# Transformer block on one core: modulation ahead of the first scores, late loads behind the first turning, variances on POOL, W1's shift in steps 0 and 2

## Chip, core and metric

The kernel runs on one NeuronCore of one Trainium2 chip. The metric is device time in microseconds of that core; all times here are in us unless marked ns. The engines are TensorE (PE in the profile, PEld for its weight loads), VectorE (DVE), ScalarE (ACT), GpSimd (POOL) and SyncE (SP), which here only issues DMAs.

## What is computed

One transformer block with adaptive layer norm, for 32 sequences of 128 tokens, 144 features, 16 heads of 9 features, in float32:

```python
mod = silu(c) @ Wa + ba                       # [32, 6*144]
sh_msa, sc_msa, g_msa, sh_mlp, sc_mlp, g_mlp = split(mod, 6, axis=1)
x = x + g_msa[:, None] * attn(ln(x) * (1 + sc_msa[:, None]) + sh_msa[:, None], Wq, Wk, Wv, Wp, bp)  # causal
x = x + g_mlp[:, None] * mlp(ln(x) * (1 + sc_mlp[:, None]) + sh_mlp[:, None], W1, b1, W2, b2)       # 144 -> 576 -> 144
```

## The kernel before

The kernel is written engine by engine: each engine has its own program, in a fixed order, and the engines meet only at semaphores. An instruction waits at its place in its engine's queue, and all behind it on that engine waits with it. x stays in SBUF for the whole run (`xr`).

Attention is a software pipeline over the 32 sequences. `step(i, u, behind, more)` exists once per engine; in step b an engine works on several sequences at once: the scores of sequence b, the QKV products of sequence b+2 (`front_qkv`), the transposes of sequence b+3 (`front_x`), the normalisation of sequence b+4, the scores by key of b-1, the weighting with values of b-2 (`weigh`), the context and projection of b-3. `behind` counts the steps since the first, up to 4, `more` those left. Steps 0 to 7 and the last ones are written out, the rest is a loop. After attention the MLP runs over pairs of sequences.

For a sequence the chain is: normalised x (`tn`), its last 16 columns repeated by POOL, transposed on PE, scaled by the modulation on ACT (`zh`, `zrest`) and DVE (`zl`), and multiplied by the split weights Wq, Wk, Wv (PE, `front_qkv`, lines 1123 to 1129). ACT copies Q and K to bfloat16 (`evacuate_high`, line 613, into `stack`), DVE makes what the rounding lost (`residuals`, lines 846 and 850), POOL splits it (`split`), SP turns `stack` by a DMA transpose into `qkT` (`turn`, line 298). PE adds the mask (line 1145) and the scores by query (line 1157); DVE takes maxima (line 860); POOL splits them, PE transposes them, ACT copies them, and SP places them into `qkT` (`place_maxima`, line 288); then PE makes the scores by key (line 1184) and ACT the exponentials (line 639).

The shift of the modulation is folded into the weights: PE multiplies shift by weight (`times_weights`, lines 1102 and 1103, for Wq, Wk, Wv ahead of step 0 and for W1 in two halves), and DVE places the result in rows of `wqkv_rest` and `w1_rest`, with a lost part (lines 915, 917 and `place_shift2`, lines 960, 962).

Statistics of layer norm are taken by DVE for all 32 sequences in four groups (2, 6, 8 and 16 sequences, as x is loaded): `first_statistics`, then `variance`, a square root on ACT (`deviation`), and `inverse_deviation` on DVE. The square root and the exponential need different tables on ACT, so a table load (line 709) stands behind the last square root.

The second modulation (for the MLP) and the gates are made on PE between the transposes of sequence 2 and the masks of step 0. W1 is rounded to a high part by POOL (lines 474, 475), then a low part by POOL (line 481), then DVE subtracts in the tail (line 950). `keep_busy` issues bfloat16 matmuls on PE whose result nobody reads.

## Time and profile before

| | |
|---|---|
| median of 3 runs | 303.02 (303.01 to 305.76) |
| profiled execution | 303.17 |
| its span, first to last instruction | 301.2 |
| busy share: PE, DVE, ACT, POOL | 93%, 73%, 75%, 66% |
| mean granted PE clock over the span | 0.977 |

An execution's time is the span and what lies around it, 1.97 us here. Matmuls are pipelined: the duration of one row contains its latency, so the distance from one row's start to the next tells how fast they follow. A row of the listing in order of time gives start, duration, engine, line, operation, tiles, shapes and count; in brackets the engine's idle time before it and what ended it. SPq is SP's DMA queue.

### The profile page before, as it was taken

What the parts mean: (1) busy time and instruction counts of PE and PEld (TensorE: products, weight loads), DVE (VectorE), ACT (ScalarE), POOL (GpSimd) and SP (SyncE); (2) the same over time, 40 slices, a digit from 0 to 9 for tenths busy, and PEclk for the clock granted to TensorE, in tenths of its full rate; (3) what the DMA queues carried; (4) which work ended last, traced back from release to release, by engine and by line L of the source; (5) the groups of instructions that cost most, each with busy time, mean ns of one, the idle gap of its engine ahead of it and who ended that gap; (6) DMA issues with size and microseconds to landing.
All of it is one profiled execution on the core that took longest, in us unless ns stands there. A gap on an engine that the chain in (4) does not pass through costs nothing.

```text
span 301.2 us, 11839 instructions
## 1 busy us (share of the span) xinstructions
PE 280.5 (93%) x3584; PEld 226.3 (75%) x3584; DVE 218.9 (73%) x632; ACT 226.4 (75%) x612; POOL 198.0 (66%) x492
## 2 busy tenths in 40 slices
PE   5898989999998999999999997887899999999995
PEld 3455557777776777777777775665799999999995
DVE  7789678898987988989888897985385535445340
ACT  5253578999998999999999996756857667575753
POOL 7434188999998999999999898876634232323221
PEclk9996599999999999999999999999999999999999
DMA  3995348758759456475665674731113223231322
GB/s 81 275 213 111 71 82 93 138 98 124 120 101 143 86 108 129 91 137 102 113 123 96 133 104 87 102 73 15 32 41 68 52 53 65 43 74 39 76 42 59
DMA packets 88243, 28.56 MB, mean 95 GB/s; under 512 B 70048, under 2 KB 87891, under 8 KB 88212
## 3 DMA queue, kind: packets, MB, share of 16 engines
q1 hardware_dynamic: 88212, 28.17, 50.6%
q8 instruction: 16, 0.26, 0.4%
q14 instruction: 15, 0.12, 0.1%
HBM read 8.73 MB, written 2.40 MB: 37 GB/s over the span
## 4 chain that ended last, share of the span: by engine, by line
PE 58%; DVE 12%; issue 9%; POOL 9%; ACT 6%; DMA 3%; POOLq 1%; SPq 1%; ACTq 1%; DVEq 0%
PE bank L1347 13%; PE bank L1203 6%; PE bank L1330 3%; PE bank L1332 3%; PE bank L1333 3%; PE bank L1331 3%; PE bank L1145 3%; PE bank L1184 3%; ACT stack L613 3%; PE bank L1228 3%; POOL P L449 3%; DVE mx L860 2%; DMA qkT<-stack 2%; ACT P L639 2%; PE bank L1157 2%
## 5 line engine op out<-in xcount | busy, mean ns | idle before, releaser
L860 DVE TENSOR_REDUCE mx<-bank 128x4 f32<-128x512 f32 x128 | 82.1, 683 | 9.5 <-PE bank L1157 9.5
L639 ACT ACTIVATE P<-bank 128x512 f32<-128x512 f32 x128 | 72.6, 593 | 11.0 <-PE bank L1184 10.9
L449 POOL TENSOR_SCALAR_AFFINE_SELECT P<-P 128x512 f32<-128x512 f32 x128 | 78.6, 637 | 3.0 <-ACT P L639 2.9
L733 ACT ACTIVATE hT<-bank,b1c 128x256 f32<-128x256 f32 (+1 forms) x80 | 36.3, 474 | 27.5 <-PE bank L1333 27.5
L1347 PE MATMUL bank<-w,hT 128*128 128x144 f32 (+1 forms) x320 | 41.9, 286 | 0.0
L613 ACT CAST stack<-bank 128x432 bf16<-128x432 f32 x64 | 30.6, 532 | 14.9 <-PE bank L1129 14.1
L1347 PEld LDWEIGHTS bank<-w,hT 128*128 128x128 f32 (+1 forms) x320 | 40.2, 190 | 0.0
L412 POOL COPY tn<-tn 128x32 f32<-128x32 f32 x64 | 13.7, 214 | 35.8 <-DVE tn L821 33.0
L1203 PE MATMUL bank<-P,vx 128*20 128x128 f32 (+1 forms) x1024 | 34.3, 274 | 1.3 <-issue 0.3
L529 POOL TENSOR_TENSOR xr<-xr,gated 128x144 f32 (+1 forms) x32 | 15.7, 497 | 26.6 <-DVE gated L1015 26.0
L1203 PEld LDWEIGHTS bank<-P,vx 128*20 128x20 f32 (+1 forms) x1024 | 25.4, 95 | 7.7 <-issue 3.0
L821 DVE TENSOR_SCALAR tn<-xr,rstd,nmr 128x144 f32 (+1 forms) x36 | 11.4, 351 | 26.8 <-PE bank L1107 26.7
L590 ACT ACTIVATE zrest<-bank,chosen,scaleT 128x128 fp32r<-128x128 f32 x64 | 29.2, 456 | 0.0
L1145 PE MATMUL bank<-ident,mask 64*128 64x256 bf16 x256 | 27.2, 279 | 1.2 <-DVE mx L860 1.2
L830 DVE SCALAR_TENSOR_TENSOR zl<-bank,scaleT,zh 128x128 fp32r<-128x128 f32 x64 | 22.0, 343 | 8.0 <-ACT zrest L590 7.7
L1184 PE MATMUL bank<-qkT 56*128 56x128 bf16 (+1 forms) x512 | 25.6, 219 | 1.6 <-DMA qkT<-mT 0.8
L1157 PE MATMUL bank<-qkT 56*128 56x128 bf16 (+1 forms) x512 | 26.7, 220 | 0.3 <-DMA qkT<-stack 0.3
L440 POOL TENSOR_TENSOR stack<-resid,stack 128x288 bf16<-128x288 f32 x32 | 23.4, 730 | 2.7
L1330 PE MATMUL bank<-zh,w_hi 128*128 128x256 f32 x80 | 24.0, 300 | 0.0
L589 ACT ACTIVATE zh<-bank,scaleT 128x128 fp32r<-128x128 f32 x64 | 23.4, 366 | 0.7 <-PE bank L1107 0.7
L1184 PEld LDWEIGHTS bank<-qkT 56*128 56x128 bf16 (+1 forms) x512 | 16.1, 94 | 10.3 <-issue 7.1
L460 POOL CAST mm<-mx 128x8 bf16<-128x8 f32 x64 | 12.7, 199 | 15.2 <-DVE mx L860 14.5
(160 smaller groups left out, 700.1 us busy)
## 6 DMA issues: line engine op xcount, KB each, us to landing
bcg<-gates SPq DMA_DIRECT2D x64, 72.0 KB, 2.9
out<-xr SPq DMA_DIRECT2D x15, 144.0 KB, 2.7
xr<-in_x SPq DMA_DIRECT2D x1, 1152.0 KB, 7.1
qkT<-mT SPq DMA_DIRECT2D x64, 4.0 KB
xr<-in_x SPq DMA_DIRECT2D x1, 576.0 KB, 4.9
w<-in_L_cond_W SPq DMA_DIRECT2D x2, 288.0 KB
qkT<-stack SPq DMA_TRANSPOSE x32, 4.3
xr<-in_x SPq DMA_DIRECT2D x1, 432.0 KB, 3.6
```

The source lines that it names most:

```text
L449: g.affine_select(out=part, in_=part, compare_op=ALU.is_ge, fill=0.0, base=0, pattern=[[0, HH // 2], [1, 128]], channel_multiplier=-1).the ...
L590: a.activation(zrest[p][:, cols], src[:, 128:256], ACT.Identity, bias=chosen[:, one], scale=scaleT[n][:, 1, one]).then_inc(s[ready], 1)
L613: last = a.copy(high_slots(p, w), src.unsqueeze(2).to_broadcast([128, H, 3, HD]))
L639: a.activation(P[p][h][:, n * HH // 2:(n + 1) * HH // 2, :], bank[ST_BANK[n]][:, :].rearrange("p (h t) -> p h t", t=128), ACT.Exp, scale=S ...
L733: a.activation(hT[q][0:n, c, :], bank[h_bank(j)[c]][0:n, 0:256], ACT.Silu, bias=b1c[0:n, c:c + 1]).then_inc(s["silu_done"], 1)
L860: v.tensor_reduce(mx[:, h, n * HH // 2:(n + 1) * HH // 2], bank[k][:, :].rearrange("p (h t) -> p h t", t=128), AX.X, ALU.max)\
L1145: mmul(bank[k][:, :].rearrange("p (h t) -> p h t", t=128)[:, :, 64 * half:64 * half + 64], mask[rows, half, :], ident2[rows, :].unsqueeze( ...
L1157: last = mmul(bank[k][:, c * 128:(c + 1) * 128], operand(u, 0, head), operand(u, 1, head), start=False, stop=True, skip_group_check=True)
L1184: last = mmul(bank[ST_BANK[n]][:, c * 128:(c + 1) * 128], operand(u, 1, head), operand(u, 0, head), start=True, stop=True)
L1203: last = mmul(bank[B_CTX][32 * c:32 * c + rows, h * 128:(h + 1) * 128], vx[u][:, head, 0:rows], P[p][h][:, n * HH // 2 + c, :], start=(e = ...
L1330: mmul(dst, w1_hi[:, f], zh[q][:, :], start=True, stop=False)
L1347: last = mmul(bank[5 + t][:, 0:D], hT[q][0:n, c, t * 128:(t + 1) * 128], w2[0:n, c, :], start=(c == 0), stop=(c == FC - 1))
```

## The change

- Start: the tails of Wq and Wk are loaded through ACT's queue instead of SP's. The transposes of sequence 0 stand between the two pairs of the first shift product. Sequences 2 and 3 are normalised on ACT instead of DVE.
- Loads: Wp and W1 are issued behind the first turn, W2 and b1 in step 2 (`load_projection`, `load_hidden`, `load_output`).
- Modulation: gates, and second shift and scale, are made by sequence in two products of two matmul pairs each, 288 columns wide (`by_sequence`), ahead of step 0. ACT copies the second one, PE transposes it in step 0, ACT copies that (`modulation_by_column`). Ten fillers become three wide and three narrow, and three wide ones ahead of the first masks.
- Statistics: those of the last 16 sequences are spread as 5, 3 and 8 over step 0 (16 in one piece before); the last variance runs on POOL in step 1 (`late_variance`), its square root and the table load on ACT in step 1 instead of 0, its inverse on DVE in step 2 instead of 0.
- W1: rounded on ACT in step 0 (POOL before). The shift halves are made in steps 0 and 2 (0 and 1 before) and placed in steps 1 and 3. The tail subtraction moves from step 2 to the last but one attention step that has new scores.

The core of the diff:

```diff
@@ SP
             for n, w in enumerate((Wq, Wk, Wv)):
                 sp.dma_start(wqkv[:, n * D:(n + 1) * D], w[0:KA, :]).then_inc(s["wqkv_in"], 16)
-                sp.dma_start(wqkv_tail[:, n * D:(n + 1) * D], thrice(w, D)).then_inc(s["wqkv_in"], 16)
+            sp.dma_start(wqkv_tail[:, 2 * D:3 * D], thrice(Wv, D)).then_inc(s["wqkv_in"], 16)
...
             turn(0, 0)
+            load_projection()
+            load_hidden()
             sequences(sp, step)
@@ SP step
+                if behind == 2:
+                    load_output()
@@ POOL
+            def late_variance():
+                c = slice(GROUPS[2], NB)
+                pool.wait_ge(s["stats"], 6)
+                g.tensor_tensor(mean_gap[:, c], st1[:, c, 1], st1[:, c, 4], ALU.subtract)
...
+                g.tensor_tensor(var[:, c], square[:, c], across[:, c], ALU.add).then_inc(s["var_ready"], 1)
@@ POOL step
-                if behind == 0:
-                    w1_high_parts()
                 if has(-1, behind, more):
                     maxima_parts(*later(i, u, -1), 1)
+                if behind == 1:
+                    w1_low_part()
+                    late_variance()
@@ ACT
+            act.wait_ge(s["norm_ready"], 4)
+            normalize1(0, 2)
             evacuate_high(0, 1)
-            scale_y(0, 2)
             act.wait_ge(s["gates_mm"], 1)
             a.copy(gates[:, :, :], ...)
-            act.wait_ge(s["mod2_mm"], 1)
-            evacuate_shift(1, bank[B_MOD2])
-            evacuate_scale(1, bank[B_MOD2], 256)
+            scale_y(0, 2)
+            normalize1(0, 3)
+            later_modulation()
@@ DVE step
                 if behind == 0:
+                    scale_y(*later(i, u, 3))
+                    first_statistics(3, GROUPS[3] + 8, NB)
+                if behind == 1:
+                    place_shift2(0)
+                if behind == 2:
                     inverse_deviation(3, GROUPS[2], NB, 0)
-                    place_shift2(0)
-                if behind == 1:
-                    place_shift2(1)
-                if behind == 2:
+                if more == 1:
                     w1_low_tail()
@@ PE
+            def by_sequence(k, first, step, name):
+                pe.wait_ge(s["wa2_in"], 48)
+                dst = bank[k][0:NB, 0:2 * D].rearrange("p (n d) -> p n d", n=2)
+                cols = [[step, 2], [1, D]]
+                mmul(dst, condT[:, 0, :], view(wa_a, first, cols), start=True, stop=False)
+                mmul(dst, condT[0:KB + 1, 1, :], view(wa_b, first, cols, KB + 1), start=False, stop=True)\
+                    .then_inc(s[name], 1)
@@ PE step
-                if behind in (0, 1):
-                    shift_weights(behind)
+                if behind in (0, 2):
+                    shift_weights(behind // 2)
```

Place 1, TensorE ahead of the first masks. Before, from the fillers to the masks of step 0 (bank 2 takes the gates, bank 5 the second modulation, `tn0` is sequence 2):

```order
L1050 MATMUL bank4<-identb 128x512 x10
...
L1129 MATMUL bank1<-wqkv_rest,zrest1 128x432
L1106 MATMUL bank0<-identf,tn0 128x128 [waits yT_ready,t_repeated]
L1107 MATMUL bank0<-identf,tn0 128x128
L1088 MATMUL bank2<-wa_a,condT 32x144 [waits wa2_in]
...
L1067 MATMUL bank5<-condT,wa_a 128x128
...
L1079 MATMUL bank5<-condT,wat_b1 64x32
L1145 MATMUL bank3<-ident2,mask 128x4x64 [waits wp_in,mask_ready,vconsts]
```

The same stretch in the changed kernel:

```order
L1109 MATMUL bank4<-identb 128x512 x3
L1306 MATMUL bank4<-wqkv_hi 128x144 x3
...
L1194 MATMUL bank1<-wqkv_rest,zrest1 128x432
L1147 MATMUL bank2<-wa_a,condT 32x288 [waits wa2_in]
L1148 MATMUL bank2<-wa_b,condT 32x288
L1171 MATMUL bank0<-identf,tn0 128x128 [waits yT_ready,t_repeated]
L1172 MATMUL bank0<-identf,tn0 128x128
L1147 MATMUL bank5<-wa_a,condT 32x288 [waits wa2_in]
L1148 MATMUL bank5<-wa_b,condT 32x288
L1109 MATMUL bank4<-identb 128x512 x3
L1210 MATMUL bank3<-ident2,mask 128x4x64 [waits mask_ready,vconsts]
```

The gates now stand ahead of the transposes of sequence 2, twelve modulation lines have become four, and the masks no longer wait for Wp.

Place 2, SP around the first turn (`qkT0<-stack0`, sequence 0). Before:

```order
L260 DMA wp_b<-in_L0_cond_bp 1x144
L234 DMA xr<-in_x 128x16x144
L263 DMA w1<-in_L0_cond_W1 128x576
L264 DMA w1_tail<-in_L0_cond_W1 48x1x576
L265 DMA w2<-in_L0_cond_W2 128x4x144
...
L272 DMA b1c<-in_L0_cond_b1 64x1
L298 DMA_TRANSPOSE qkT0<-stack0 128x16x128 [waits stack_ready]
L298 DMA_TRANSPOSE qkT1<-stack1 128x16x128 [waits stack_ready]
L316 DMA gates<-gates_sb 32x288 [waits gates_ev]
L288 DMA qkT0<-mT0 4x4x128 [waits mT_ev]
```

In the changed kernel:

```order
L239 DMA xr<-in_x 128x16x144
L307 DMA_TRANSPOSE qkT0<-stack0 128x16x128 [waits stack_ready]
L263 DMA wp_a<-in_L0_cond_Wp 128x144 [waits pads]
L264 DMA wp_b<-in_L0_cond_Wp 16x144
L265 DMA wp_b<-in_L0_cond_bp 1x144
L269 DMA w1<-in_L0_cond_W1 128x576
L270 DMA w1_tail<-in_L0_cond_W1 48x1x576
L307 DMA_TRANSPOSE qkT1<-stack1 128x16x128 [waits stack_ready]
L297 DMA qkT0<-mT0 4x4x128 [waits mT_ev]
L329 DMA gates<-gates_sb 32x288 [waits gates_ev]
```

Wp and W1 moved behind the first turn and ahead of the second; W2 and b1 are further down, in step 2.

Place 3, ACT in step 0 (`vx1` is V of sequence 1, `stack0` then takes Q and K of sequence 2). Before:

```order
L622 COPY vx1<-bank1 128x8x2x9 [waits qmid_ready]
L613 CAST stack0<-bank1 128x16x27 [waits turned0,qkv_done]
L613 CAST stack0<-bank1 128x16x27
L602 ACTIVATE tn0<-xr,nmr,rstd 128x144 [waits xT_done]
L630 COPY mT0<-bank7 16x128 [waits mT_done]
L589 ACTIVATE zh1<-bank0,scaleT0 128x128 [waits qkv_done,xT_done]
L590 ACTIVATE zrest1<-bank0,chosen,scaleT0 128x128
L564 ACTIVATE sd<-var 128x24 [waits var_ready]
L709 ACT_TABLE_LOAD
```

In the changed kernel:

```order
L641 COPY vx1<-bank1 128x8x2x9 [waits qmid_ready]
L709 CAST w1_hi<-w1 128x576 [waits pads,w1_in]
L710 CAST w1_rest<-w1_tail 48x576
L632 CAST stack0<-bank1 128x16x27 [waits turned0,qkv_done]
L632 CAST stack0<-bank1 128x16x27
L718 COPY shiftT1<-bank5 128x128 [waits mod2_T]
...
L722 ACTIVATE scaleT1<-bank5 64x32
L621 ACTIVATE tn0<-xr,nmr,rstd 128x144 [waits xT_done]
L649 COPY mT0<-bank7 16x128 [waits mT_done]
L608 ACTIVATE zh1<-bank0,scaleT0 128x128 [waits qkv_done,xT_done]
```

Two copies of W1, with a wait for its load, stand ahead of the Q and K copy, and four of the modulation behind it; the square root and the table load have left step 0.

## Rows read from the trace of the kernel before

**Rows 1.** Stretch of 10 us: PE, PEld, DVE, ACT, POOL busy (instructions), clock, DMA, GB/s.

```profile
60.00:70.00 10.00, 9.97 (x173) 7.71 (x171) 8.94 (x23) 9.49 (x28) 9.23 (x25) 1.00 0.64 94
```

**Rows 2.** PE in order of time, the masks that open steps 0, 1, 4, 5.

```profile
24.35 0.39 PE L1145 MATMUL bank<-ident,mask 64*128 64x256 bf16 x4
...
32.06 0.61 PE L1145 MATMUL bank<-ident,mask 64*128 64x256 bf16 x4
...
51.23 0.39 PE L1145 MATMUL bank<-ident,mask 64*128 64x256 bf16 x4
...
56.47 0.39 PE L1145 MATMUL bank<-ident,mask 64*128 64x256 bf16 x4
```

**Rows 3.** Stretches of 0.2 us, PE alone: length, busy (instructions), clock, DMA, GB/s.

```profile
25.20:25.40 0.20, 0.06 (x1) 0.88 1.15 215
...
39.00:39.20 0.20, 0.20 (x2) 0.98 0.03 6
```

**Rows 4.** PE in order of time: last product of QKV 0, fillers, gates.

```profile
14.65 0.70 PE L1129 MATMUL bank<-wqkv_rest,zrest 128*128 128x432 f32 x1
...
15.57 3.79 PE L1050 MATMUL bank<-identb 128*128 128x512 bf16 x10
...
20.30 0.43 PE L1088 MATMUL bank<-wa_a,condT 128*32 128x144 f32 x2
```

**Rows 5.** SP's queue in order of time: the tail of Wv, Wp, what follows it, two turns.

```profile
6.23 0.73 SPq L252 DMA_DIRECT2D wqkv_tail<-in_L_cond_Wv  x1
...
9.32 0.57 SPq L258 DMA_DIRECT2D wp_a<-in_L_cond_Wp  x1
...
10.74 0.41 SPq L234 DMA_DIRECT2D xr<-in_x  x1
...
18.41 2.93 SPq L298 DMA_TRANSPOSE qkT<-stack  x1
...
23.17 2.08 SPq L298 DMA_TRANSPOSE qkT<-stack  x1
```

**Rows 6.** Landing of the turns, tile qkT: issued in 18 to 20, in 30 to 32.

```profile
DMA to landing us min/median/max: 5.7/5.7/5.7
...
DMA to landing us min/median/max: 4.3/4.3/4.3
```

**Rows 7.** ACT in order of time.

```profile
9.04 0.55 ACT L662 CAST wqkv_rest<-wqkv_tail 48x432 fp32r<-48x432 f32 x1 [0.52 <-DMA wqkv_tail<-in_L_cond_Wv]
...
27.15 0.96 ACT L613 CAST stack<-bank 128x432 bf16<-128x432 f32 x2 [1.95 <-PE bank L1129]
...
30.80 1.28 ACT L709 ACT_TABLE_LOAD   x1
```

**Rows 8.** DVE in order of time.

```profile
22.43 3.43 DVE L769 BATCH_NORM_STATS2 st<-xr 128x6 f32<-128x144 f32 x16
...
28.21 0.46 DVE L846 TENSOR_TENSOR resid<-bank,stack 128x288 f32<-128x288 f32 x1
...
29.20 1.29 DVE L860 TENSOR_REDUCE mx<-bank 128x4 f32<-128x512 f32 x2 [0.17 <-PE bank L1157]
...
30.81 0.30 DVE L801 RECIPROCAL guess<-sd 128x24 f32<-128x24 f32 x1 [0.32 <-ACT sd L564]
...
31.80 0.18 DVE L813 SCALAR_TENSOR_TENSOR nmr<-mean_sum,rstd 128x24 f32<-128x24 f32 x1
...
40.58 0.35 DVE L830 SCALAR_TENSOR_TENSOR zl<-bank,scaleT,zh 128x128 fp32r<-128x128 f32 x1
...
45.44 0.75 DVE L950 TENSOR_TENSOR w_rest<-w_tail,w_rest 16x576 fp32r<-16x576 f32 x1
...
50.95 0.34 DVE L830 SCALAR_TENSOR_TENSOR zl<-bank,scaleT,zh 128x128 fp32r<-128x128 f32 x1
...
199.65 1.29 DVE L860 TENSOR_REDUCE mx<-bank 128x4 f32<-128x512 f32 x2 [0.53 <-PE bank L1157]
```

**Rows 9.** POOL in order of time: the low part of W1.

```profile
38.69 1.40 POOL L481 TENSOR_TENSOR w_lo<-w,w_hi 128x576 fp32r<-128x576 f32 x1
```

More of the change, by code:

```diff
@@ L313, in step @@
                     load_gate(*later(i, u, -2))
+                if has(0, behind, more):
+                    place_maxima(i, u, 0)
                 if behind == 0:
@@ L316, in step @@
                     sp.dma_start(gates_dram.rearrange("b (n d) -> b n d", n=2), gates[:, :, :]).then_inc(s["gates_out"], 16)
-                if has(0, behind, more):
-                    place_maxima(i, u, 0)
                 if behind == 1:
@@ L694, in step @@
                     evacuate_high(*later(i, u, 2))
+                if behind == 0:
+                    modulation_by_column()
                 if has(4, behind, more):
                     normalize1(*later(i, u, 4))
+                if behind == 1:
+                    deviation(3, GROUPS[2], NB)
+                    a.activation(table[:, :], cond_silu[:, D:D + 1], ACT.Exp)
                 if has(0, behind, more):
@@ L700, in step @@
                     exponentials(*later(i, u, -1), 0, 0)
+                if behind == 1:
+                    exponentials(*later(i, u, -1), 0, 1)
                 if has(-3, behind, more):
@@ L704, in step @@
                     scale_y(*later(i, u, 3))
-                if has(-1, behind, more):
+                if has(-1, behind, more) and behind > 1:
                     exponentials(*later(i, u, -1), 0, 1)
-                if behind == 0:
-                    deviation(3, GROUPS[2], NB)
-                    a.activation(table[:, :], cond_silu[:, D:D + 1], ACT.Exp)
+                if behind == 3:
+                    act.wait_ge(s["norm_ready"], 6)
                 if more == 0:
@@ L967, in step @@
                     scale_y2(0, 0)
-                if has(2, behind, more) and behind > 0:
+                if has(2, behind, more) and behind > 1:
                     scale_y(*later(i, u, 2))
+                if behind == 3:
+                    place_shift2(1)
                 if has(-4, behind, more):
@@ L1097, in _, with modulation_by_column @@
+            def modulation_by_column():
+                pe.wait_ge(s["mod2_ev"], 1)
+                at = 0
+                for k, n in enumerate((KA, KB, KA, TAIL)):
+                    last = tr(bank[B_MOD2][0:n, 2 * D + k * NB:2 * D + (k + 1) * NB], mod2[:, at:at + n],
+                              identf[0:NB, 0:NB])
+                    at += n
+                last.then_inc(s["mod2_T"], 1)
             shift_by_column(bank[2], 0, "mod_mm")
-            scale_by_column(bank[1], 0, D, 0, "mod_mm")
@@ L1100, in times_weights @@
-            def times_weights(dst, n, w, tail, cols, wide):
+            scale_by_column(bank[1], D, "mod_mm")
+            def times_weights(dst, n, w, tail, cols, wide, between=lambda: None):
                 mmul(dst[:, 0:wide], shiftT[n][:, 0, :], w[:, cols], start=True, stop=False)
+                between()
                 return mmul(dst[:, 0:wide], shiftT[n][0:KB, 1, :], tail[0:KB, cols], start=False, stop=True)
```

149 lines of the change are left out of this document (86 added, 63 removed).

## Prediction, made before the changed kernel ran

> **What bounds the kernel now.** I began with the span in stretches of 10 us. In steady state a step (one sequence of 128 tokens in attention) is bound by TensorE: it is busy 9.97 of 10 us, with DVE at 8.94 and ACT at 9.49 close behind [rows 1]. I then read the list of TensorE's instructions in order of time for the first mask matmuls of each step [rows 2]: step 0 begins at 24.35, step 1 at 32.06, step 4 at 51.23 and step 5 at 56.47. So a steady step takes 5.2 to 5.3 us, step 0 takes 7.7, and the four steps before step 4 together 26.9, 5.7 to 6 more than four steady ones. Finer stretches date the clock [rows 3]: it falls to 1.2 GHz at 25.36 and is back at 2.4 GHz by 39.0. The records show 1.0 from the start, but the ten filler matmuls of 512 columns at 15.57 take 3.79 us [rows 4]; at 1.2 GHz they would take 4.27, at 2.4 GHz 2.13, so the clock was low there too, nearly to their end. All that the change touches lies in these 51 us, but for one operation near 198 us. The end of the ramp is what counts: all later steps follow at TensorE's pace.
>
> **First turning.** SP issues the DMA transpose of sequence 0 ("turn") at 18.41 and it lands 5.7 us later, at 24.1; the turn at 30.7 lands after 4.3 [rows 5, 6]. The first of them stands behind the loads of x, Wp, W1, W2 and b1; the other has the queue to itself. TensorE starts the masks at 24.35, behind the modulation that began at 20.30 [rows 2, 4]. So two things end at once there, and the change takes up both: Wp and W1 are issued behind the turn, W2 and b1 two steps later, and the modulation becomes two products of two pairs, 288 columns wide, ahead of smaller fillers.
>
> When is the turn issued? At the earliest where it is now. Two Q and K tails leave SP for ACT, so the last V tail is issued about 1.7 us before its 6.23, and the weights no longer arrive at 9.04 [rows 5, 7]. TensorE can then run the first pair of the shift product (L1102) right behind the first modulation. But the transposes of sequence 0 now stand behind it, some 0.4 us later, and on DVE the six statistics of group 1 still precede the copies of the shift. So the last product of the first QKV stays at its 14.65 [rows 4], within 0.2: no term. The turn at 18.4 then lands after 4.3, at 22.7; scores of step 0, which followed the masks of 24.35 by 0.2, can start 1.9 us sooner.
>
> TensorE: the fillers go from ten (3.79 us) to two groups of three, with three narrow products, so QKV 1 starts when DVE has its operand, over 1 us sooner. Gates and second modulation fall from twelve such lines to four: L1088, two passes of 144 columns, takes 0.43 us [rows 4], so 288 columns take 0.6 to 0.86 and the four 2.4 to 3.4. With transposes and fillers that ends at 22.4 to 23.4: at worst 0.7 behind the turn, which the next stall covers.
>
> **What is late next: W1 on ACT.** W1's two rounding copies (L474, L475) leave POOL and go to ACT in step 0, in front of the copy of Q and K of sequence 2. ACT reaches them at 22.7 and waits for W1. SP issues the turn (18.41, and 2.08 for it as for the second one, at an emptier queue), then Wp (1.42 from 9.32 to the issue behind it at 10.74 [rows 5]), then W1 (0.4, as that issue), and starts W1's tail near 22.3. The V tail took 2.8 us from issue (6.23) to use (9.04) [rows 5, 7]; that gives 25.1. The tail of W1 has four times the bytes (108 against 27 KB), so 25.1 is the near bound; the far one is the first turn's 5.7 us, which would be 28.0. I take 25.3, near the row of the same shape.
>
> By the Trainium skill, "DMA: Bandwidth & Descriptors", section Rules for kernel authors, an outermost dimension of three, as these tripled tails have, keeps a transfer on three DMA engines at most. An estimate from that page's 27 GiB/s per engine makes the extra 27 KB per engine cost 0.9 us, so W1 at 26.0 and the sum below 0.7 us worse. The trace of before shows neither case alone.
>
> Two ACT copies of 576 columns: L662's 432 columns took 0.55 [rows 7], so 0.73 each if in proportion, less if part of it is fixed; I take 0.65. ACT is at the Q/K copy at 26.6, where it was at 27.15 [rows 7]: **only 0.55 us gained**, though the scores had gained 1.9. TensorE meets the same stall: step 0's W1 shift needs the second scale and shift, which ACT copies behind that Q/K copy, so TensorE is idle from about 25.4 to 28.1.
>
> **From there, the chain on DVE.** From 26.6: ACT copy 0.96, two residuals of 0.46, maxima of two banks 1.29 [rows 7, 8], done at 29.7 (30.5 before). Scaling 0.6, then the last eight statistics at 0.21 each (16 took 3.43 [rows 8]), 31.9; maxima, 33.2. Where these stand, before had the variance (about 1), the inverse deviation (five operations, 1.2 from 30.81 to the end of the last at 31.80 [rows 8]) and W1's first shift (two operations like the residuals', 0.9); the first goes to POOL, the second to step 2, the third to step 1. Residuals of sequence 3 and maxima, 35.3; shift, 36.2. ACT meanwhile: POOL splits W1's low part (1.40 [rows 9]), waits for the statistics at 31.9, and makes the variances in seven small operations. DVE's five take 0.25 each with their gaps, the low bound; the high one is 0.4 with POOL's rendezvous. I take 0.25: 33.6. Square root and table load (1.28 [rows 7], about 1.6 together), a small copy, two exponentials and the scaling of sequence 4 (by their work before 2.0 together): DVE starts that one at 37.2, where it did at 40.58 [rows 8]. **The gain is 3.4 us here**, if the clock is up. Then it gives back: maxima 38.5, residuals behind ACT's copy 40.5, maxima 41.8, inverse deviation 43.0, scaling 43.6, second shift 44.4, maxima 45.7, and so on to the scaling of sequence 6 at 48.4 against 50.95 [rows 8]. That is 2.5 us, and TensorE's step 4 begins as much sooner than 51.23. W1's tail subtraction (0.75) moves from step 2 to near 198 us, where DVE's idle time of 0.53 ahead of the next maxima [rows 8] covers all but 0.2.
>
> **Sum.** The profiled execution took 303.17 us (span 301.2 and 1.97 around it; the median shown is 303.02). 303.17 - 2.5 + 0.2 = 300.9. For the sum's unknowns: W1 at 25.1 to 28.0 moves it from -0.2 to +2.7, POOL's variances by up to +1.0, the casts by +0.2.
>
> **Rivals.** (A) the sum: 300.9, its own range 299.8 to 301.8.
>
> (B) The clock is low in part of the ramp. Fewer wide fillers may not lift it ahead of the first scores, or it falls in the new idle stretch near 25.4 to 28.1. For it: it fell at 25.36 before, with the engine hardly idle, but busy on narrow modulation [rows 3, 4]. Against it: that modulation has shrunk to half, and fillers stand behind it. Price: step 0 of before ran at the lower level and took 2.4 us over a steady one, which bounds the loss of a step; most of DVE's and ACT's work on the chain above doesn't depend on that clock, so I take 0.5 for each of two steps: 301.9. By the Trainium skill, "TensorE: Matmul & The Clock Gate", section Why this matters for your kernels, idle stretches between bursts of matmuls bring the throttled rate back. That page speaks for the fall; this trace shows a fall without such a stretch.
>
> (C) W1 comes later, at 26.2 or more: 301.8 to 303. A later W1 is paid in full, since ACT's Q/K copy stands behind it.
>
> (D) W1 comes by about 24, or the early chain gains what I gave it nothing for: then step 0 keeps most of the 1.9 us: 299.6.
>
> (E) Slower: the clock stays low past step 2, when all engines are full. A step at the low level costs up to 2.4 us over a steady one (step 0, above). Two such steps more than before (4.4 to 4.8) against a gain of some 1.3 without the clock give about 306.3. It decides where the clock is still low past about 45 us; before it rose at 39.
>
> (F) The loads of W2 and b1, five issues (2.5 us of SP) ahead of a placement of maxima in step 2, delay the scores by key of sequence 1: that maxima copy is ready near 38.9, SP is free near 40.8, so 1.9 late, of which exponentials ending at 42 hide nearly all: 301.2. It shifts A a little and has no chance of its own. That moving the loads does nothing for the turn is possible too (5.7 again, 24.1): since W1 is later than that, the sum hardly changes.
>
> **Numbers.** A 0.46, B 0.24, C 0.12, D 0.12, E 0.06. The likeliest is 300.9. The range to leave two in ten out goes from 299.2 (most of D) to 302.8 (above most of C). A measurement here tells a change from none at about 1%, so 300.0 and 306.0: faster takes D and a quarter of A, 0.23; slower is most of E, 0.05; the rest, 0.72, within 1%.
>
> **What would show it.** First turn landing near 22.7, scores of step 0 near 22.8. ACT idle ahead of the W1 copies with W1's tail as releaser, until about 25.3; TensorE idle ahead of the first W1 shift. Clock at 1.0 all through 20 to 40. DVE's scaling of sequence 4 near 37.2, and TensorE's step 4 near 48.7. I am wrong if ACT finds W1 there, if the clock falls again, or if step 4 begins at another distance from 51.23 than 2.5 us.

## The result, and the profile after

The changed kernel took 309.45 us (median; 307.89 to 311.80) beside 304.27 for the kernel before in the same rounds: ratio 1.019, 95% interval 1.014 to 1.024. It is **slower**, by about 5 us (1.4 to 2.4%); the forecast was 300.9. In all results here the ratio leaves out executions that lie over 1.5% above the fastest of their kernel, so a median can lie above what its ratio says.

The profiled execution took 311.80 us, span 309.77 against 301.20. I read it in the order of the prediction: SP's queue, ACT, TensorE, then DVE. SP, in order of time (answers to [rows 5]):

```profile
19.10 1.62 SPq L307 DMA_TRANSPOSE qkT<-stack  x1
20.77 1.29 SPq L263 DMA_DIRECT2D wp_a<-in_L_cond_Wp  x1
...
22.91 0.36 SPq L269 DMA_DIRECT2D w<-in_L_cond_W  x1
23.31 0.79 SPq L270 DMA_DIRECT2D w_tail<-in_L_cond_W  x1
...
41.44 1.07 SPq L274 DMA_DIRECT2D w<-in_L_cond_W  x1
...
44.10 0.52 SPq L281 DMA_DIRECT2D b1c<-in_L_cond_b  x1
44.67 0.71 SPq L297 DMA_DIRECT2D qkT<-mT  x1
```

ACT, in order of time (answers to [rows 7]): the copies of W1, the copy of Q and K of sequence 2 behind them, then step 1.

```profile
28.23 0.67 ACT L709 CAST w_hi<-w 128x576 fp32r<-128x576 f32 x1 [2.27 <-DMA w_tail<-in_L_cond_W]
28.81 0.67 ACT L710 CAST w_rest<-w_tail 48x576 fp32r<-48x576 f32 x1
29.38 0.94 ACT L632 CAST stack<-bank 128x432 bf16<-128x432 f32 x2
...
36.87 0.22 ACT L583 ACTIVATE sd<-var 128x24 f32<-128x24 f32 x1 [0.76 <-POOL var L494]
37.10 1.28 ACT L751 ACT_TABLE_LOAD   x1
...
38.65 1.06 ACT L658 ACTIVATE P<-bank 128x512 f32<-128x512 f32 x2
```

W1's tail, issued at 23.31, is there at 28.2, and the Q and K copy stands at 29.38 where it stood at 27.15. TensorE, in order of time (answers to [rows 2, 4]): modulation, fillers, the masks that open steps 0 to 4 (29.45 is the second half of step 0), the last product of QKV of sequence 2 (L1194), and the stall in step 2, where TensorE waits for the exponentials `P`.

```profile
20.18 1.17 PE L1147 MATMUL bank<-wa_a,condT 128*32 128x288 f32 x2
...
25.19 1.46 PE L1109 MATMUL bank<-identb 128*128 128x512 bf16 x3
26.59 0.61 PE L1210 MATMUL bank<-ident,mask 64*128 64x256 bf16 x4
...
28.80 0.42 PE L1194 MATMUL bank<-wqkv_rest,zrest 128*128 128x432 f32 x1
...
29.45 0.39 PE L1210 MATMUL bank<-ident,mask 64*128 64x256 bf16 x4
...
32.05 0.28 PE L1210 MATMUL bank<-ident,mask 64*128 64x256 bf16 x1
...
37.75 0.53 PE L1210 MATMUL bank<-ident,mask 64*128 64x256 bf16 x4
39.86 0.61 PE L1249 MATMUL bank<-qkT 56*128 56x128 bf16 x8 [1.57 <-ACT P L658]
...
47.52 0.39 PE L1210 MATMUL bank<-ident,mask 64*128 64x256 bf16 x4
...
53.71 0.39 PE L1210 MATMUL bank<-ident,mask 64*128 64x256 bf16 x4
```

Step 4 begins at 53.71 where it began at 51.23. The masks of 0.61 and of 0.39 are the same four matmuls at the two levels of the clock: it was still low at 26.6 and up by 29.4. Stretches of the span (length; PE, PEld, DVE, ACT, POOL busy; granted clock; DMA share; GB/s) show where it was low later:

```profile
25.70:26.90 1.20, 1.20 (x7) 0.30 (x7) 0.00 (x0) 0.26 (x2) 0.12 (x1) 1.00 0.13 52
...
28.95:39.10 10.15, 7.05 (x69) 3.99 (x67) 8.97 (x25) 6.96 (x21) 7.02 (x22) 1.00 0.48 83
39.20:45.90 6.70, 6.04 (x47) 4.17 (x47) 3.89 (x9) 5.28 (x16) 4.29 (x10) 0.50 0.66 129
46.00:185.90 139.90, 134.27 (x2254) 102.55 (x2254) 123.36 (x316) 128.35 (x355) 123.74 (x300) 1.00 0.66 112
186.00:192.70 6.70, 6.18 (x60) 4.68 (x64) 3.69 (x10) 3.29 (x9) 5.61 (x15) 0.50 0.29 58
192.80:213.20 20.40, 16.67 (x285) 12.05 (x277) 16.78 (x45) 13.21 (x36) 14.25 (x36) 1.00 0.39 65
213.30:216.60 3.30, 3.30 (x30) 2.80 (x34) 1.12 (x4) 1.45 (x3) 1.27 (x4) 0.50 0.09 24
```

Three falls: in step 2, near the end of attention, and where the MLP starts. (The first row is discussed below, with W1.) To compare runs I use one mark throughout, the start of the first maxima of a sequence in DVE's list in order of time; the last columns are the distance between two such marks, and from the last one to the end of the span:

| run | seq. 1 | seq. 2 | seq. 3 | seq. 4 | 2 to 3 | 28 to 29 | 31 to end |
|---|---|---|---|---|---|---|---|
| before | 33.78 | 41.11 | 46.74 | 52.17 | 5.63 | 7.04 | 101.55 |
| changed, first profile | 34.56 | 41.00 | 49.41 | 54.65 | 8.41 | 9.64 | 104.43 |
| again | 33.86 | 40.59 | 49.12 | 54.36 | 8.54 | 8.39 | 102.87 |
| gap_fillers | 34.15 | 40.63 | 48.41 | 53.65 | 7.78 | 7.03 | 103.83 |
| output_early | 33.52 | 39.96 | 48.37 | 53.61 | 8.41 | 7.04 | 103.87 |
| gap_and_output | 34.42 | 40.72 | 48.52 | 53.76 | 7.80 | 8.37 | 103.87 |
| stats_first | 33.55 | 39.88 | 49.39 | 54.63 | 9.51 | 8.32 | 103.88 |
| casts_last | 33.71 | 40.13 | 48.55 | 53.79 | 8.41 | 9.66 | 104.43 |
| loads_first | 30.36 | 36.77 | 45.18 | 50.42 | 8.41 | 7.04 | 103.82 |
| tail_back | 34.01 | 40.42 | 49.59 | 54.83 | 9.18 | 7.03 | 102.24 |
| inverse_early | 35.30 | 42.99 | 50.08 | 55.57 | 7.10 | 8.39 | 103.98 |
| best_a | 30.13 | 36.93 | 46.46 | 51.83 | 9.53 | 8.27 | 102.22 |
| best_b | 29.96 | 36.76 | 42.58 | 47.82 | 5.82 | 8.35 | 103.77 |
| best_c | 31.42 | 39.23 | 47.73 | 52.97 | 8.51 | 7.03 | 102.20 |
| best_d | 30.37 | 37.18 | 43.00 | 48.23 | 5.82 | 7.03 | 102.25 |

By these marks the 8.57 us of span are: 2.48 up to sequence 4, 0.61 from there to sequence 28, 2.60 from 28 to 29, and 2.88 from 31 to the end. In the next profile of the same kernel (again, span 306.32) they are 2.19, 0.28, 1.35 and 1.32 (and -0.02 from 29 to 31), 5.12 in sum, about what the medians differ by.

### The profile page after: what moved, and what is told of

Read it like the earlier page. It is cut to its first block, busy times and chain, and to the rows that moved or that the text cites. A ratio compares the mean times of both kernels' runs of the same rounds, so it can differ in the third digit from the quotient of the medians.

```text
span 309.8 us, 11818 instructions
## 1 busy us (share of the span) xinstructions
PE 286.1 (92%) x3571; PEld 228.9 (74%) x3571; DVE 219.1 (71%) x624; ACT 229.8 (74%) x618; POOL 197.4 (64%) x495
## 3 DMA queue, kind: packets, MB, share of 16 engines
q1 hardware_dynamic: 88110, 28.12, 49.2%
## 4 chain that ended last, share of the span: by engine, by line
PE 54%; POOL 10%; issue 9%; ACT 9%; DMA 8%; DVE 7%; SPq 1%; POOLq 1%; ACTq 1%; DVEq 0%
PE bank L1418 13%; PE bank L1268 6%; PE bank L1401 3%; PE bank L1402 3%; PE bank L1404 3%; PE bank L1403 3%; ACT stack L632 3%; PE bank L1249 3%; POOL P L459 3%; ACT P L658 3%; PE bank L1293 3%; DMA qkT<-mT 2%; PE bank L1210 2%; DVE mx L917 2%; DMA qkT<-stack 2%
## 5 line engine op out<-in xcount | busy, mean ns | idle before, releaser
L1268 PE MATMUL bank<-P,vx 128*20 128x128 f32 (+1 forms) x1024 | 35.4, 281 | 0.9 <-issue 0.3
L878 DVE TENSOR_SCALAR tn<-xr,rstd,nmr 128x144 f32 (+1 forms) x34 | 10.8, 351 | 27.2 <-PE bank L1172 27.2
L609 ACT ACTIVATE zrest<-bank,chosen,scaleT 128x128 fp32r<-128x128 f32 x64 | 29.2, 456 | 0.0
L1249 PE MATMUL bank<-qkT 56*128 56x128 bf16 (+1 forms) x512 | 25.9, 221 | 3.2 <-DMA qkT<-mT 1.6
L1222 PE MATMUL bank<-qkT 64*128 64x128 bf16 (+1 forms) x512 | 27.0, 222 | 0.3 <-DMA qkT<-stack 0.3
L450 POOL TENSOR_TENSOR stack<-resid,stack 128x288 bf16<-128x288 f32 x32 | 23.4, 731 | 2.7
L1402 PE MATMUL bank<-zl,w_hi 128*128 128x256 f32 x80 | 23.0, 287 | 0.0
```

What stands on the lines that cost most here:

```text
L609: a.activation(zrest[p][:, cols], src[:, 128:256], ACT.Identity, bias=chosen[:, one], scale=scaleT[n][:, 1, one]).then_inc(s[ready], 1)
L1249: last = mmul(bank[ST_BANK[n]][:, c * 128:(c + 1) * 128], operand(u, 1, head), operand(u, 0, head), start=True, stop=True)
L1268: last = mmul(bank[B_CTX][32 * c:32 * c + rows, h * 128:(h + 1) * 128], vx[u][:, head, 0:rows], P[p][h][:, n * HH // 2 + c, :], start=(e = ...
L1402: mmul(dst, w1_hi[:, f], zl[q][:, :], start=False, stop=False)
```

## Experiments

All edits are to the changed kernel unless said; ratios are to the kernel before.

**again**: no edit. 

> The changed kernel once more, unedited, so that the others have a neighbour on the same chip. The three falls of the clock in its first profile (at 39.2, 185.9 and 213.2 us) are either all of its making or partly chance. If the fall at 39.2 follows from the idle stretch ahead of it, it is there again and step 4 begins near 53.7 again; the two late falls, in stretches whose work is the same as before the change, should then be absent in some executions, which would put the time near 306 to 309 instead of 311.8. If all three are there again, the late ones belong to the change too.

309.64 us, ratio 1.020 (1.015 to 1.025). The clock was up by 23 here, and step 0's maxima came at 23.66 instead of 27.65. Little of those 4 us was left at sequence 1: 33.86 against 34.56. ACT's list tells why:

```profile
27.54 0.67 ACT L709 CAST w_hi<-w 128x576 fp32r<-128x576 f32 x1 [4.57 <-DMA w_tail<-in_L_cond_W]
28.12 0.67 ACT L710 CAST w_rest<-w_tail 48x576 fp32r<-48x576 f32 x1
28.69 0.94 ACT L632 CAST stack<-bank 128x432 bf16<-128x432 f32 x2
```

TensorE had the product for that copy done by 24.6:

```profile
24.25 0.36 PE L1194 MATMUL bank<-wqkv_rest,zrest 128*128 128x432 f32 x1
```

So W1 held the Q and K copy for 4 us here, and decided when step 1 began. In the first profile the low clock alone would have held it nearly as long: the product ended at 29.2 (28.80 and 0.42), and the copy began at 29.38. The fall near 186 was there again, shorter; the one at 213 was not.

**loads_first**

```diff
-            turn(0, 0)
             load_projection()
             load_hidden()
+            turn(0, 0)
```

> Wp and W1 are issued ahead of the first turn again, as in the kernel before; W2 and b1 stay in step 2, the copies of W1 stay on ACT. Theory W1: W1 is in by about 20, ACT does not wait for it, Q and K of sequence 2 are copied at 24.5 to 26.5; the turn may land up to 1.4 us later (5.7 instead of 4.3 to 4.8 after its issue), which costs step 0 about 1 us and step 1 nothing: step 1's first maxima near 31, 2 to 3 us sooner than in the changed kernel, and the time about 2 us less. Theory TURN (the late landing of the first turn was the limit, as the change supposes): step 0 and all behind it 1 to 1.5 us later than in the changed kernel.

304.21 us, ratio 1.002 (0.998 to 1.006): this order alone is worth 1.8%. SP's queue in order of time:

```profile
13.33 0.35 SPq L269 DMA_DIRECT2D w<-in_L_cond_W  x1
13.73 0.75 SPq L270 DMA_DIRECT2D w_tail<-in_L_cond_W  x1
18.67 7.55 SPq L307 DMA_TRANSPOSE qkT<-stack  x2
```

W1 is issued 9 us sooner than in the changed kernel. ACT in order of time, the same three rows as above:

```profile
23.42 0.66 ACT L709 CAST w_hi<-w 128x576 fp32r<-128x576 f32 x1
23.99 0.67 ACT L710 CAST w_rest<-w_tail 48x576 fp32r<-48x576 f32 x1
25.16 0.96 ACT L632 CAST stack<-bank 128x432 bf16<-128x432 f32 x2 [0.50 <-PE bank L1194]
```

TensorE in order of time, masks and scores of step 0:

```profile
23.51 0.39 PE L1210 MATMUL bank<-ident,mask 64*128 64x256 bf16 x4
23.74 0.39 PE L1222 MATMUL bank<-qkT 64*128 64x128 bf16 x8
```

ACT finds W1 there, TensorE finds the turn landed, and sequence 1 comes 3.5 us sooner than in again (30.36), sequence 4 3.9 sooner. The closest neighbour is after_late (below), the changed kernel with an edit at the end of attention only: its step 0 has its maxima at 24.17, as here (24.16), but it copies Q and K at 28.26 and has its marks of sequences 1 and 4 at 33.44 and 53.49. At all three places loads_first is 3.1 us sooner. Theory TURN falls: with Wp and W1 ahead of it the turn landed 4.7 us after its issue, and 4.8 in the changed kernel. The view of the tile qkT, for the turn issued in 18 to 21, in loads_first:

```profile
DMA to landing us min/median/max: 4.7/4.7/4.7
```

The same view of the changed kernel:

```profile
DMA to landing us min/median/max: 4.8/4.8/4.8
```

So these views show no gain at the turn from moving Wp and W1 behind it. Against the 5.7 of [rows 6], W2 and b1 have left the stretch ahead of it in both; that these made the difference is argued, not shown.

**casts_last**: the W1 copies move on ACT, not the loads.

```diff
                 if has(1, behind, more):
                     evacuate_v(*later(i, u, 1))
-                if behind == 0:
-                    w1_high_parts()
...
+                if behind == 0:
+                    w1_high_parts()
                 if behind == 3:
```

> ACT's two copies of W1 move from the head of step 0, ahead of the copy of Q and K of sequence 2, to ACT's end of step 0; nothing else is changed. In the neighbour (again) ACT waits 4.57 us for W1's tail and copies Q and K at 28.69, and step 1's first maxima stand at 33.86 although step 0's stand at 23.66. Theory W1 (the load's late arrival, paid in full by what stands behind the copies on ACT): Q and K are copied near 25.5 where the clock rose early (near 28.5 where it did not), step 1's first maxima come 2 to 3 us sooner, and most of it stays to step 4 and to the end: 2 us faster than the changed kernel. TensorE's W1 shift then waits for W1 itself (about 27.5), at the end of step 0, so no more than 3. Rival CLOCK or QUEUE alone: step 1 sooner, but step 4 at the same 53.7 to 54.4 less at most 0.7.

307.17 us, ratio 1.010 (1.004 to 1.016), 1% under again: the direction of the time is as theory W1 has it. The profile can't show the size in the ramp. In it the clock rose only at 28, so QKV of sequence 2 itself was late and Q and K were copied behind it, at 28.51. Against the first profile of the changed kernel, where the clock also rose late, sequences 1 and 4 came about 0.85 sooner, but 0.62 of that is the first turn's earlier issue (18.48 against 19.10).

**gap_fillers, output_early, gap_and_output**: TensorE filled where it idled; W2 and b1 issued in step 0; both.

```diff
+                if behind == 2:
+                    for _ in range(4):
+                        mask_scores(i, u, 0)
                 if has(-2, behind, more):
                     scores_by_key(*later(i, u, -2), 1)
...
                     scores_by_query(i, u, 1)
+                    if behind == 1:
+                        keep_busy(4, B_XT)
                     transpose_m(i, u, 0)
```

```diff
-                if behind == 2:
+                if behind == 0:
                     load_output()
```

> TensorE gets work that nobody reads where it idled in step 1 and at the start of step 2: four wide fillers ahead of the wait for the maxima parts (37.3), and the masks of step 2 four times more ahead of the wait for the exponentials (38.1 to 39.8). Theory CLOCK (the idle stretch brings the fall at 39.2, and step 2 at the lower level costs 2.8 us): no fall near 39, step 2 takes about 7 us instead of 9.8, step 4 begins near 51.0 instead of 53.7, and the time falls by 2.7. Theory QUEUE (SP's five loads in step 2 delay the placement from 41.7 to 44.7, whatever the clock): step 2 still takes over 9 us, step 4 begins at 53 or later, time unchanged.

308.28 us, ratio 1.016 (1.011 to 1.021). The clock stayed up from 37.4, yet step 2 took 7.78.

> W2 and b1 are issued in step 0, behind the turn of sequence 1, where SP has nothing to do until 31.3, instead of in step 2. Theory QUEUE: the placement that stood at 44.67 is issued at about 41.7, step 2 is 2 to 3 us shorter, step 4 begins near 51, the time falls by 2.5. Theory CLOCK: step 2 still runs at the lower level and is filled by TensorE's work, so it gets at most 0.5 shorter; step 4 begins at 53.2 to 53.7. W2 may also slow the placement and the turn in step 0, which would add up to 0.5.

308.37 us, ratio 1.016 (1.011 to 1.022). The placement went from 44.67 to 40.67, and step 2 took the same 8.41: SP's queue was not what held it.

> Two edits together that were run apart: fillers in TensorE's idle stretches of step 1 and 2, and W2 and b1 issued in step 0. Apart, each left step 2 (from its first maxima to those of step 3) at 7.78 (clock up all through, placement waiting for SP) and 8.41 (placement not waiting, clock low to 44.0) against 5.63 before. If the two causes overlap, so that either alone keeps the loss, step 2 falls to 6 to 6.6 here and the time is 1.5 to 2 us less than with either edit. If neither is the cause, it stays over 7.5, and the work on DVE that was moved there (the inverse deviation, 1.95 us ahead of the scaling of sequence 5) is.

307.99 us, ratio 1.014 (1.008 to 1.020), step 2 at 7.80. This profile had the clock up from 28 through the rest of the ramp:

```profile
28.10:45.00 16.90, 13.79 (x165) 8.53 (x168) 13.05 (x35) 13.19 (x37) 11.43 (x31) 1.00 0.63 114
```

So with the clock up and the queue free, 2.2 of the 2.8 us remained. What stands in them is on DVE (in order of time, between the maxima of sequence 2 and of sequence 3):

```profile
40.72 1.27 DVE L917 TENSOR_REDUCE mx<-bank 128x4 f32<-128x512 f32 x2
...
43.74 1.28 DVE L917 TENSOR_REDUCE mx<-bank 128x4 f32<-128x512 f32 x2
44.94 0.29 DVE L858 RECIPROCAL guess<-sd 128x24 f32<-128x24 f32 x1
...
46.31 0.55 DVE L870 SCALAR_TENSOR_TENSOR nmr<-mean_sum,rstd 128x24 f32<-128x24 f32 x1
46.90 0.35 DVE L887 SCALAR_TENSOR_TENSOR zl<-bank,scaleT,zh 128x128 fp32r<-128x128 f32 x1
...
48.52 1.29 DVE L917 TENSOR_REDUCE mx<-bank 128x4 f32<-128x512 f32 x2
```

The inverse deviation takes 1.96 us here (44.94 to the scaling at 46.90), and W1's second shift, between the scaling and the maxima, 0.99 (47.53 to 48.52). In the kernel before neither stood in step 2, but the tail subtraction did, with 0.78 (45.44 to 46.22). 1.96 + 0.99 - 0.78 is 2.17, which is what remained.

**stats_first**: statistics and variance of the last 16 sequences as before, ahead of step 0, and the square root and the table load in step 0.

```diff
-            first_statistics(3, GROUPS[3], GROUPS[3] + 5)
+            first_statistics(3, GROUPS[3], NB)
+            dve.wait_ge(s["stats"], 4)
+            variance(st1, GROUPS[2], NB)
...
-                    late_variance()
```

> The part of the change on statistics is undone: the last 16 statistics in one piece ahead of step 0 and the last variance on DVE behind them, square root and table load on ACT in step 0 (its inverse stays in step 2). DVE had 2.15 us idle of 4 in 24 to 28. Theory VARIANCE (ACT's wait of 0.76 for POOL's variance and the table load of 1.28 stand ahead of the first exponentials in step 1, and so make TensorE's idle stretch): the exponentials start near 36.5 instead of 38.65, the scaling of sequence 4 near 38 instead of 40.3, no idle stretch over 1 us, no fall near 39, step 4 near 49.5 to 50.5 and the time 3 to 4 us less. If it is not the variance, step 4 stays within 0.5 of 53.7.

309.02 us, ratio 1.014 (1.007 to 1.021). The exponentials of step 1 did start at 36.65, 2 us sooner, but the clock fell at 39 all the same, stayed low for 10 us, and step 2 took 9.51. So the variance on POOL does delay the exponentials, but undoing that neither kept the clock up nor brought step 4 forward: theory VARIANCE, as it was put, falls. What the edit is worth with the clock up isn't shown.

**inverse_early**: the inverse deviation at the end of step 1.

```diff
                 if behind == 1:
                     place_shift2(0)
-                if behind == 2:
                     inverse_deviation(3, GROUPS[2], NB, 0)
```

> The one edit: the inverse of the last deviations (five operations on DVE) goes from the end of step 2, ahead of the scaling of sequence 5, to the end of step 1, where DVE waited 1.51 for the scaling of sequence 4. Step 2 (from its first maxima to those of step 3) took 5.63 before, 8.41 in most runs of the changed kernel, and still 7.80 with the clock up and SP free. Theory DVE (the work moved into steps 2 and 3 is on the path): step 2 falls by about 1.9, step 1 grows by 0.4 to 0.5, step 4 begins 1.4 to 1.5 sooner than in the changed kernel, and the time falls by as much. Theory CLOCK (step 2 is TensorE's work at the lower level): step 2 stays at 8 or more, time unchanged.

309.52 us, ratio 1.019 (1.012 to 1.025): nothing gained. Step 2 fell by 1.3, but step 1 grew from 6.4 or 6.7 to 7.69, and the clock was low from 30 to 47. One profile can't part the two here; the versions below do.

**tail_back**: W1's tail subtraction in step 2 again.

```diff
                     inverse_deviation(3, GROUPS[2], NB, 0)
-                if more == 1:
                     w1_low_tail()
```

> W1's tail subtraction goes back from the last but one attention step to step 2, behind the inverse deviation. From the first maxima of the last sequence to the end of the span it took 101.55 us before, 102.87 to 104.43 in the runs with the move, of which falls of the clock near 205 to 213 are a part. If the move costs more than the 0.2 that the prediction gave it (its 0.75 on DVE late in attention delays the normalised pair, POOL's sum and the second group of statistics), this tail falls to 101.6 to 102.3; the ramp gets 0 to 0.8 longer for it. If the move is free, the tail stays at 102.9 or more and the time rises by 0 to 0.8.

307.16 us, ratio 1.012 (1.006 to 1.019). From sequence 31 to the end 102.24 instead of 102.87, step 2 0.6 to 0.8 longer. DVE's list in again shows what the subtraction delays late in attention: the normalised pair, and by POOL's sum the statistics, at 3.74 after the maxima where that was 3.23 before (202.88 against 199.65).

```profile
201.78 0.75 DVE L1003 TENSOR_TENSOR w_rest<-w_tail,w_rest 16x576 fp32r<-16x576 f32 x1
202.56 0.62 DVE L878 TENSOR_SCALAR tn<-xr,rstd,nmr 128x144 f32<-128x144 f32 x2
...
203.45 1.29 DVE L917 TENSOR_REDUCE mx<-bank 128x4 f32<-128x512 f32 x2
...
207.19 0.31 DVE L954 BATCH_NORM_STATS2 st<-xr 128x6 f32<-128x144 f32 x1 [0.43 <-POOL xr L478]
```

**best_a, best_b, best_c**: loads_first, inverse_early and the tail subtraction in step 6 (`if isinstance(i, int) and 4 * i + u == 6`), together; then also gap_fillers; then also `keep_busy(10)` for the three wide and three narrow fillers.

> Three edits of the changed kernel that each aim at one term: Wp and W1 ahead of the first turn, the inverse of the deviations in step 1, W1's tail subtraction in step 6, where TensorE sets the pace and DVE has about 0.5 idle a step. If the three terms add up: step 4's first maxima near 49.0 (50.42 with the loads alone, 52.17 before), the tail from the last first maxima to the end 102.0 to 102.9 instead of 103.8, and the time near 301, 0.7% under the kernel before. If the ramp is bound by something else by then, step 4 stays at 50.4 and the time at 302 to 303.

304.29 us, ratio 1.000 (0.992 to 1.008).

> The same with the fillers of gap_fillers in TensorE's idle stretches of steps 1 and 2. In both runs with these fillers the clock stayed up between 37 and 45. If the clock costs step 2 something beside DVE's work, step 2 gets up to 1 us shorter than in best_a and the time lies 0.5 to 1 below it; if DVE's chain hides the lower level, the two are equal, and the fillers, which start later than the waits they fill, may cost 0.3.

304.64 us, ratio 0.994 (0.986 to 1.003). The two differ in the fillers alone, and by the profile in the clock of step 2: in best_a it was low from 33.2 to 46.8, so through all of that step. A stretch of step 2 in best_a (columns as above):

```profile
40.00:46.00 6.00, 6.00 (x63) 3.49 (x59) 3.41 (x8) 2.65 (x9) 2.98 (x7) 0.50 0.59 106
```

The same stretch in best_b, where step 3 begins within it:

```profile
40.00:46.00 6.00, 5.87 (x118) 4.28 (x116) 5.70 (x14) 5.29 (x16) 4.89 (x13) 1.00 0.60 106
```

In the same 6 us TensorE does 63 matmuls or 118, busy nearly throughout in both. With DVE's chain out of the way, a step 2 that is low all through costs 3.7 us more (9.53 against 5.82). With the inverse deviation back in step 2 it takes the same: stats_first was low from 38.8 to 49.2, all of its step 2, and took 9.51.

```profile
39.00:49.00 10.00, 9.63 (x91) 6.04 (x86) 7.36 (x18) 5.00 (x14) 5.71 (x13) 0.50 0.73 142
```

So TensorE at the low level (9.5) and DVE's chain with the inverse in it (7.8) lie side by side, and step 2 takes the longer one. In the runs with 8.41 the low level lasted through a part of step 2 only (in output_early to 44.0, of 39.96 to 48.37), so their 0.6 over 7.80 is not the price of a whole step.

> The same with the ten wide fillers of the kernel before in place of three wide and three narrow ones ahead of the second QKV. The clock rose at 18.4 to 20.3 in five runs of the changed kernel and its edits and at 28.0 to 28.9 in four. If the smaller number of wide fillers is why it comes late at times, it rises near 18.5 here; the second QKV starts up to 1 us later with the longer filler. Expected within 0.7 of best_b, above it if the fillers delay the first scores, below it if best_b's clock rose only at 28.

302.24 us, ratio 0.997 (0.990 to 1.005). The clock fell at 30 and at 41 in its profile: ten wide fillers do not hold it.

**before_late, after_late**: eight wide fillers where TensorE waits for the maxima of sequence 27, in the kernel before and in the changed one. **best_d, best_e**: the same in best_b and best_c.

```diff
+                if more == 3:
+                    pe.wait_ge(s["yT_ready"], NB - 1)
+                    keep_busy(8, B_XT)
                 if has(-1, behind, more):
                     transpose_m(*later(i, u, -1), 1)
```

> The kernel before, with eight wide fillers on TensorE where it waits 1.98 us for the maxima of sequence 27 (POOL computes a power ahead of them). The changed kernel has the same wait. If the fall of the clock near 183 to 187 is chance that strikes both kernels, the kernel before has it in some executions (its times spread from 302 to 307), and the fillers take the upper ones away: median 302 to 303, narrower than the unedited kernel beside it. If it belongs to the change, nothing happens here: same median, same spread. MLP: from the first maxima of the last sequence to the end 101.5 if its 0.65 belongs to the change, 102.2 if it is the execution or the chip.

303.24 us, ratio 1.000 (0.996 to 1.005): no effect on the kernel before.

> The changed kernel with the same eight fillers. The fall there cost 1.3 us (3.4 us long) or 2.6 (6.8 us long) between the first maxima of sequences 28 and 29. If chance strikes both kernels alike, the ratio to the kernel before, itself sometimes struck, falls from 1.019 to about 1.012 to 1.015; if the fall is the change's own, to 1.01 and below. The ramp (2.2 to 2.7 at step 4) and W1's tail subtraction (0.7) stay in any case, so it can't get under 1.01.

307.43 us, ratio 1.015 (1.009 to 1.022). Sequences 28 to 29 took 7.02 or 7.03 in all four profiles with these fillers; of the 13 other profiles of the changed kernel and its edits (table) eight have 8.3 to 9.7 there and five 7.03 or 7.04. The ratio is lower than that of again, but the intervals overlap.

> best_b with the late fillers: loads ahead of the turn, inverse deviation in step 1, tail subtraction in step 6, fillers in the idle stretches of steps 1 and 2, and now of step 28. In best_b's profile the clock stayed up through the ramp (step 4's first maxima at 47.82, 4.35 sooner than before) and fell at 180; its times were 301.8, 302.2 and twice 307. Expected: step 4 near 48, no fall near 180, median 300 to 302, ratio 0.985 to 0.995. If the times stay split between 302 and 307, the split is made elsewhere (an early fall in the ramp, as in best_a and best_c).

301.99 us, ratio 0.992 (0.988 to 0.997): faster than both kernels, though by under 1.3% against the one before. In its profile (execution 299.94) the clock fell nowhere before the end; the page's clock row, 40 slices:

```profile
PEclk9999999999999999999999999999999999999999
```

> best_c (ten wide fillers ahead of the second QKV) with the late fillers. best_c's clock fell at 30.3 and 40.6 in its profile, and step 4 came at 52.97, but its other times were 301.3 to 302.3. Expected: median within 0.7 of best_d; under it if the early fillers make the clock's rise surer, over it if they only delay the second QKV.

301.16 us, ratio 0.992 (0.989 to 0.996), not told apart from best_d. Its profiled execution is a long one (304.47): TensorE waited 2.08 us for a placement of maxima to land, the clock fell at 52.6, and sequences 4 to 5 took 8.77 us instead of 5.24.

## Why the prediction was wrong, step by step

The sign was wrong because the ramp's forecast gain of 2.5 at step 4 became a loss of 2.2 to 2.5. Without the late W1 the change does gain in the ramp (loads_first: sequence 4 at 50.42 against 52.17, 1.75), and then gives it back between sequence 31 and the end (103.82 against 101.55: a fall of the clock, 1.0; the tail subtraction, about 0.6; and a rest of some 0.65 that is open).

**First turn.** The issue "at the earliest where it is now" held in again (18.41) and was 0.7 off in the first profile (19.10). The landing came down from 5.7 to 4.8, most of the way to the 4.3 expected. But Wp and W1 had no part in that.

**TensorE ahead of step 0.** The modulation was to end at 22.4 to 23.4. It did in again (masks at 22.96) and not in the first profile (26.59), where the clock was still low: each of the four lines of 288 columns took 1.16 or 1.17, and 0.67 in again. This is the first half of rival B. It cost little beside W1 (sequence 1 at 34.56 against 33.86, and the turn and W1 were themselves issued 0.7 later there), since W1 came later still, by 0.2.

**W1 on ACT: the step that failed first.** "25.3, near the row of the same shape", with 25.1 to 28.0 as bounds. In the first profile it was 28.2, and 27.1 to 29.0 in the nine profiles that load and copy W1 in this order, 4.4 to 5.7 us behind the issue, where the forecast had 3.0. Of the 2.9 us in the first profile 1.0 is the issue (23.31 instead of 22.3) and 1.9 the way from issue to use. The tail of Wv was no measure for it.

The stretch of 25.70 to 26.90 above shows the DMA engines almost empty (0.13 of sixteen, so two engines' worth) while ACT waits for that tail. By the Trainium skill, "DMA: Bandwidth & Descriptors", section Rules for kernel authors, an outermost dimension of three keeps a transfer on three engines at most; this row agrees. The 27 GiB/s per engine of that page of the Trainium skill had given an estimate of 26.0, which was still 2 us too early, half of it by the issue. A finer cut of the same trace shows a DMA share of 0.01 from 25.30 to 26.00 and of 0.19 (three engines' worth, 76 GB/s) from 26.10 to 27.10. If those bytes are the tail's, whose rows of 2304 bytes would fit (40 packets of over 2 KB passed from 25.2 to 27.2), the time was lost ahead of its first byte and not in its rate; what held it there is not shown.

Rival C's rule, that a later W1 is paid in full, was right, and loads_first beside after_late shows it (3.1 us at the copy, and 3.1 still at sequence 4); its chance of 0.12 was too small, and its price of 1 to 2 as well.

**The DVE chain.** The scaling of sequence 4 stood at 40.34 instead of 37.2, 3.1 later, of which W1 is 2.9. (In that profile the product for the Q and K copy was late by nearly as much; in again W1 alone held it.) From there to the scaling of sequence 6 I forecast 11.2 us; it took 12.96 (53.30). Part of that is an error in the sum: it goes from 37.2 straight to maxima that end at 38.5, and leaves out the scaling's own two operations (0.66, 40.34 to 41.00). The inverse deviation was put at 1.2, from [rows 8], and took 2.0 at its new place (in the first profile 45.83 to the scaling at 47.79; its last two operations take 0.55 each, where the last took 0.18). W1's second shift was put at 0.8 and took 1.0. The rest, some 0.4, lies in the wait for ACT's copy, 1.61 with the clock low and 1.01 in gap_and_output with it up.

**The clock, rivals B and E.** I priced a fall at 0.5 a step because "most of DVE's and ACT's work on the chain above doesn't depend on that clock", and rival E put 2.4 as the most a step can lose. best_a against best_b shows 3.7 for a step 2 that is low throughout. E was to decide "where the clock is still low past about 45 us": it was low to 46 in the first profile. E stood at 0.06 and gave 306.3, the nearest of the rivals, but its clock is not what the result hangs on: the profiled execution of gap_and_output, with the clock up from 28 to past 45, still took 308.20.

By the Trainium skill, "TensorE: Matmul & The Clock Gate", section Why this matters for your kernels, idle stretches bring the throttled rate back. The runs agree on the whole: with TensorE's gaps filled, five of six profiles had no low stretch in step 2; without them all ten had one.

**The tail.** The subtraction was to cost 0.2 and cost 0.6 to 0.8 (102.87 in again and 103.07 in after_late against 102.24 in tail_back), since what waits behind it is not the next maxima but the normalised pair of the MLP.

**Not foreseen at all.** The fall near the end of attention (1.3 or 2.6 us) and the one at the start of the MLP (1.0 to 1.6). The stretch ahead of the first is much the same in both kernels, a wait for POOL of 1.98 us before and 2.19 in the changed one. That the kernel before meets more falls in some executions than in its profile is likely from its spread (302.0 to 308.1 over 29 executions, with a mean granted clock of 0.977 in those near 302 and 0.955 to 0.961 in those above 307). But where they lie isn't known, and before_late did not bring its time down, so whether the change makes them more frequent stays open. Also open: the MLP takes 0.4 to 0.65 us longer in every profile of the changed kernel and its edits (102.2 from sequence 31 to the end at best, against 101.55 and 101.75 in before_late) with the same instructions. It is spread evenly over the MLP: pairs of sequences follow at 5.29 us, where it was 5.24 and 5.25.

Rival F held in its conclusion: the placement was 3 us late, worse than the 1.9 reckoned, and moving it changed nothing measurable.

## What to carry to other kernels

A load that moves behind something is due where its first reader stands, and everything behind that reader on its engine pays for it: ask which row shows a transfer of the same shape, and if none does, reckon with the far bound. A ramp's work that moves from a step in which an engine waits to one in which all are full is no longer free, whatever it cost before. Where a pipeline fills, put the clock's two levels into the sum for each step, since the same matmuls are hidden at one level and the bound at the other.

## What was not expected of the hardware

The same program had its clock up by 23 us in one execution and only at 29 in another (changed kernel, again and first profile), and it fell at other places in nearly every profile. In the records the clock reads 1.00 in the first 29 us of the changed kernel, while the durations (masks of 0.61, then 0.39) show the lower level; the durations are the surer guide there.
